# A transformer layer on one core: the query and key split moved behind float32 transposes, operand layout by DMA, and one generated order over all steps

## The diff under test

The order of split and transposes is turned round, and with it the transport. Before, values of q and k came token by token into `pm`, were split into three bf16 pieces each, written in six groups to `parts`, and 32 transposes per step brought the pieces to `QT`. Now q and k alone are loaded to `qk` in float32, two groups of four float32 transposes bring them to PSUM, and there they are split: ScalarE rounds the first piece, VectorE takes the rest (`R1`), GpSimd makes the second and third piece. The three pieces are stored to DRAM (`pieces_d`), and twelve DMAs per step read them back into six groups of 16 rows for each operand. The operands are plain bf16 tensors `QTq` and `QTk` with three buffers in place of two; v is loaded straight into `vext`. The maxima's pieces are transposed in bf16. The placing of the `strips` regions and the cuts of the exponentials change as well. `merge` and `timeline`, one order for each step, are replaced by `schedule`, which models five engines and all 16 steps at once and gives each engine one list; `T` and `SPLIT` of a step come about two steps ahead. The two first steps' transposes and splits lie in the front stage. The scores of the routing are transposed (`ST`) before they are stored to `s_d`.

```diff
...
-def wait_apart(engine, semaphore, value):
-    engine.wait_ge(semaphore, value)
-    if not isinstance(value, int):
-        engine.nop(nofuse=True)
+TERMS = ((0, 2), (0, 1), (0, 0), (1, 0), (2, 0), (1, 1))
+STRIP_AT = (0, 4096, 7680, 0, 4096, 7680, 9216, 10240)
+ROOM = ((1, 3), (1, 4), (1, 7), (0, 0), (0, 1), (0, 2), (0, 2), (0, 2))
+FIRST = ([("T", f, h) for f in range(2) for h in range(2)]
+         + [x for c in range(4) for x in
+            [("C", 0, c, k) for k in range(6)] + ([("MT", 0, c - 1)] if c else []) + [("C", 0, c, k) for k in range(6, 12)]])
+LAG = 0.2
+SOON, LATER, BEHIND = 0.22, 15.0, 3.2
+STEP, PACE = 26.5, 33.0
+TENSOR = {"T": 0.95, "MT": 0.12, "OT": 0.95, "R": 0.12, "S": 0.15, "ST": 0.25}
+VECTOR = {"R1": 0.68, "MT": 0.25, "OT": 0.75, "S": 0.25, "ST": 0.2, "SMAX": 1.2}
+SCALAR = {"P1": 0.6, "OUT": 1.1, "RX": 0.5, "R": 0.25}
+GPSIMD = {"SPLIT": 2.2, "MAX": 1.0, "CAUSAL": 0.72, "RA": 1.6, "S": 2.9, "ROUTES": 1.8}
+SYNC = {"LQK": 2.0, "LV": 0.6, "STORE": 0.6, "LOAD": 2.0, "LM": 0.5, "SA": 0.5, "S_OUT": 0.5, "S_IN": 3.0, "BULK": 4.0}
+LANDS = {"LQK": 9.0, "LV": 8.0, "STORE": 4.0, "LOAD": 8.0, "LM": 2.3, "SA": 6.0, "S_OUT": 2.5, "S_IN": 3.0, "BULK": 12.0}
...
+def schedule():
+    ENGINES = ("Tensor", "Vector", "Scalar", "Pool", "Sync")
+    done, order, now = {}, {e: [] for e in ENGINES}, {e: 0.0 for e in ENGINES}
+    slots = []
+    chains = {
+        ("Tensor", "T"): [("T", f, h) for f in range(2, STEPS) for h in range(2)],
...
+        ("Tensor", "PV"): [("PV", q, kb, h) for q in range(STEPS) for kb, h in PVS],
+        ("Tensor", "OT"): [("OT", q, h) for q in range(STEPS - 1) for h in range(2)],
+        ("Tensor", "R"): [("R", r) for r in range(N_ITERS)],
+        ("Tensor", "S"): [("S", r) for r in range(ROUNDS)],
+        ("Tensor", "ST"): [("ST",)],
+        ("Scalar", "P1"): [("P1", f, h) for f in range(2, STEPS) for h in range(2)],
...
+        ("Sync", "LM"): [("LM", 0, 3)] + [("LM", f, c) for f in range(1, STEPS) for c in range(4)],
+        ("Sync", "SA"): [("SA", q) for q in range(STEPS - 1)],
+        ("Sync", "S_OUT"): [("S_OUT",), ("S_IN",), ("BULK",)],
...
+                              done.get(("landed", ("LM", q, EXPS[j][1][0]))) if EXPS[j][0] == 0 else 0.0)
+            if kind == "PV":
+                _, q, kb, h = x
+                return latest(after(("Pool", ("CAUSAL", q, kb))), done.get(("landed", ("LV", q))),
...
+            if kind == "S":
+                return after(("Vector", x))
+            return after(("Vector", ("SMAX",)))
+        if kind == "LQK":
+            return after(("Tensor", ("T", x[1] - 1, 1)))
+        if kind == "LV":
+            return after(("Tensor", ("PV", x[1] - 2, 7, 1)))
+        if kind == "STORE":
+            return after(("Pool", ("SPLIT", x[1], 1)))
+        if kind == "LOAD":
+            return latest(done.get(("landed", ("STORE", x[1]))),
...
+    def due(engine, x):
+        kind = x[0]
+        if kind == "T":
+            return STEP * (x[1] - 2.5 + 0.24 * x[2])
+        if kind == "C":
+            return STEP * (x[1] - 1.16 + (12 * x[2] + x[3]) / 48)
...
+    def backlog(engine, x, start):
+        taker = {"C": "Vector", "E": "Scalar"}.get(x[0]) if engine == "Tensor" else None
+        return BEHIND * max(0.0, now[taker] - start) if taker else 0.0
+    while any(chains.values()):
+        best = None
+        for engine in ENGINES:
+            choice = []
+            for (of, _), chain in chains.items():
+                if of == engine and chain:
+                    at = ready(engine, chain[0])
+                    if at is not None:
+                        choice.append((at, due(engine, chain[0]), chain))
+            if choice:
+                start = max(now[engine], min(c[0] for c in choice))
+                pick = min((c for c in choice if c[0] <= start + SOON),
+                           key=lambda c: c[1] + LATER * max(0.0, c[0] - start) + backlog(engine, c[2][0], start))
+                if best is None or start < best[0]:
+                    best = (start, engine, pick[2])
+        start, engine, chain = best
+        x = chain.pop(0)
+        start = max(start, ready(engine, x))
+        end = start + takes(engine, x)
+        now[engine] = done[engine, x] = end
+        order[engine].append(x)
+        if engine == "Tensor" and x[0] not in ("E", "PV"):
+            slots.append(x)
+        if engine == "Sync":
+            done["landed", x] = end + LANDS[x[0]]
+    return order, slots, done
...
+    order, slots, _ = schedule()
+    place = {x: (n % FRONT_SLOTS, n // FRONT_SLOTS) for n, x in enumerate(FIRST)}
+    held = [len(FIRST[s::FRONT_SLOTS]) for s in range(FRONT_SLOTS)] + [0] * (MS - FRONT_SLOTS)
+    for n, x in enumerate(slots + [("OT", NQ - 1, h) for h in range(2)]):
+        place[x] = n % MS, held[n % MS] + n // MS
+    for f in range(NQ):
...
         unscale = sb("unscale", [P, NT])
         s_tok = sb("s_tok", [P, NT])
         strips = sb("strips", [P, 10752])
-        QT = sb("QT", [P, 2, 4096])
-        parts = sb("parts", [P, 2, 32 * W])
-        pm = sb("pm", [P, 2, 32, 3 * D])
-        r1 = sb("r1", [P, 32, 2 * D])
+        QTq = sb("QTq", [P, 3, 4096], BF16)
+        QTk = sb("QTk", [P, 3, 4096], BF16)
+        qk = sb("qk", [P, 8, 4, 2 * D])
+        pieces = sb("pieces", [P, 3, 1024], BF16)
+        r1 = sb("r1", [P, 2, 512])
+        sT = sb("sT", [NT, P])
         vext = sb("vext", [P, 2, 32, 32])
         osb = sb("osb", [P, 1024])
         rden = sb("rden", [P, 2, 4, 4])
...
-            def load_pm(i, u):
-                wait_apart(sp, qkv_st[0], 32 * i + 16 * u + 16)
-                wait_apart(sp, qkv_st[1], 32 * i + 16 * u + 16)
-                sp.dma_start(pm[:, u, :, :], pm_rows[bass.ds(2 * i + u, 1)].rearrange("a p n f -> (a p) n f")
-                             ).then_inc(pm_in[u], 16)
-            for i in range(0, FRONT_FROM // 2):
+            def load_qk(f):
+                if f > 0:
+                    s, at = place["T", f - 1, 1]
+                    sp.wait_ge(full[s], at + 1)
                 for u in range(2):
-                    store_qkv(i, u)
...
+            def load_v(q):
+                if q < 2:
+                    sp.wait_ge(dconst, N_DCONST)
+                else:
+                    sp.wait_ge(pv_done, NPV * (q - 1))
+                for u in range(2):
+                    sp.wait_ge(qkv_st[u], 16 * (q + 1))
+                sp.dma_start(vext[:, q % 2, :, 0:D], pm_rows[q:q + 1, :, :, 2 * D:3 * D].rearrange("a p n f -> (a p) n f")
+                             ).then_inc(v_in[q % 2], 16)
+            def store_pieces(f):
+                sp.wait_ge(piece_done, 4 * f + 4)
+                sp.dma_start(pieces_d[f], pieces[:, :, :]).then_inc(pieces_st, 16)
+            def load_pieces(f, part):
+                if part == 0:
+                    sp.wait_ge(pieces_st, 16 * (f + 1))
+                    if f >= 3:
+                        sp.wait_ge(qk_ps, NE * (f - 2))
+                rows = pieces_d[f].rearrange("(c y d) k n -> y k d c n", c=4, y=2)
+                for n in range(4 * part, 4 * part + 4):
+                    y, i = n // len(TERMS), n % len(TERMS)
+                    operand = (QTq, QTk)[y][D * i:D * (i + 1), f % 3, :].rearrange("d (c n) -> d c n", c=4)
+                    sp.dma_start(operand, rows[y, TERMS[i][y]]).then_inc(qk_in[f % 3], 16)
+            def load_m(f, c):
+                s, at = place["MT", f, c]
+                sp.wait_ge(free[s], at + 1)
+                sp.dma_start(QTq[W:W + 3, f % 3, c * 1024:(c + 1) * 1024].rearrange("i (n p) -> i n p", p=P),
                              mT[:, c, :]).then_inc(m_in[c], 16)
-            for t in range(FRONT_FROM, NT):
+            for t in range(NT):
                 store_qkv(t // 2, t % 2)
-                if t == NT - 10:
-                    wait_apart(sp, v_done, 1)
-                    wait_apart(sp, split_done, 5)
-                    load_pm(1, 0)
-                if t in (NT - 6, NT - 4, NT - 2):
-                    load_m(-1, 0, (t - NT + 6) // 2)
-            wait_apart(sp, qkv_done, NT)
-            sp.dma_start(s_d.rearrange("(t p o) -> p t o", p=P, o=1), s_tok[:, :].unsqueeze(2), allow_slow_non_contiguous=True).then_inc(s_st, 16)
-            def store_sa(i, u, where):
+                if t == 4:
+                    load_qk(0)
+                elif t == 6:
+                    load_v(0)
+                elif t == 9:
...
+            def store_s():
+                s, at = place["ST",]
+                sp.wait_ge(free[s], at + 1)
+                sp.dma_start(s_d.rearrange("(t p) -> t p", p=P), sT[:, :]).then_inc(s_st, 16)
+            def load_s():
+                sp.wait_ge(s_st, 16)
...
+            for item in order["Sync"]:
+                if item[0] == "LQK":
+                    load_qk(item[1])
+                elif item[0] == "LV":
+                    load_v(item[1])
+                elif item[0] == "STORE":
```

(200 more changed lines are left out.)

698 lines of the change are left out of this document (300 added, 398 removed), and 4 rows, old and new, of the table EXPS.

## What the kernel has to compute

```python
def _L0_attn_ref(inputs, W_qkv, b_qkv, W_out, b_out):
    x = inputs @ W_qkv + b_qkv                      # 256 -> 768
    x = x.reshape(Bv, HEADS, Sv, -1)                # a plain reshape, heads ahead of tokens
    q, k, v = jnp.split(x, 3, axis=-1)
    qk = jnp.einsum('bhse,bhte->bhst', q, k) * scale
    attn = jax.nn.softmax(qk + mask, axis=-1)
    sa = jnp.einsum('bhst,bhte->bhse', attn, v).reshape(Bv, Sv, -1)
    return sa @ W_out + b_out
# coor_descent_route, 50 times on s = x @ routing_token:
    a = constant - EPS * jax.nn.logsumexp((s + b) / EPS, axis=-1, keepdims=True)
    b = -jax.nn.relu(s + a)
# then top_k of the scores, and
x = x + attention(xn) + light_ffn(xn) + heavy_ffn(chosen rows of xn)
```

## The kernel as it stood

| what | value |
| --- | --- |
| time, median of 3 | 921.78 us |
| profiled execution's own time | 923.62 us |
| its span | 921.8 us |
| mean granted clock of TensorE | 0.958 |
| busy PE, DVE, ACT, POOL | 813.1, 632.2, 473.2, 456.1 us |
| bytes moved by DMA | 56.95 MB in 170858 packets |
| last tile of the front stage copied out | about 139 us |
| outputs of a step copied out (`osb`), steps 1, 2, 14, 15 | 260.46, 297.88, 749.23, 777.29 us |
| end of the 16 steps, begin of the last stages | 778 us |

### One profiled run, no edit

How to read it: one execution, slowest core, us unless ns; L and a number is a source line. 1 busy time by engine, 2 the same in 40 slices (tenths; PEclk the granted TensorE clock), 3 DMA queues, 4 the chain that set the end, 5 groups by cost and what they waited for, 6 DMA issues and landing times.

```text
span 921.8 us, 14758 instructions
## 1 busy us (share of the span) xinstructions
PE 813.1 (88%) x4839; PEld 402.8 (44%) x4839; DVE 632.2 (69%) x1924; ACT 473.2 (51%) x972; POOL 456.1 (49%) x955
## 2 busy tenths in 40 slices
PE   4889983788899999999999999999999978998897
PEld 2455541334343343434434434334444423876465
DVE  5626772576779888898888898988878830263511
ACT  1242332345566676676767766667665646221320
POOL 3391400765753746637446465374654547134322
PEclk9899996797999999999999999999999999998999
DMA  9554423114030220202202112022010131554122
GB/s 287 175 161 149 138 95 53 35 38 97 3 47 3 48 42 8 48 5 45 49 3 48 15 36 47 3 48 44 6 14 4 14 74 33 147 187 133 46 23 23
DMA packets 170858, 56.95 MB, mean 62 GB/s; under 512 B 140448, under 2 KB 165664, under 8 KB 170784
## 3 DMA queue, kind: packets, MB, share of 16 engines
q1 hardware_dynamic: 160992, 52.35, 23.2%
q0 software_dynamic: 1536, 2.10, 1.4%
q10 hardware_dynamic: 8256, 1.57, 0.9%
HBM read 31.09 MB, written 22.04 MB: 58 GB/s over the span
## 4 chain that ended last, share of the span: by engine, by line
PE 56%; DVE 15%; ACT 9%; POOL 9%; issue 4%; DMA 4%; SPq 3%; DVEq 0%; POOLq 0%; ACTq 0%
PE ps L1041 13%; PE ps L986 9%; PE ps L1023 8%; ACT strips L817 7%; DVE ps L1314 6%; PE ps L945 6%; PE ps L978 4%; DVE mx L1317 4%; PE ps L1206 3%; PE ps L1137 3%; PE ps L1219 3%; DMA s_d<-s_tok 2%; PE ps L1095 2%; SPq L574 1%; PE ps L992 1%
## 5 line engine op out<-in xcount | busy, mean ns | idle before, releaser
L817 ACT ACTIVATE strips<-ps 128x512 f32<-128x512 f32 (+2 forms) x624 | 321.9, 577 | 232.6 <-PE ps L1023 228.7
L1314 DVE CUSTOM_DVE_ANT_0 ps<-ps,maskrow 128x128 f32<-128x128 f32 (+3 forms) x512 | 246.3, 503 | 36.1 <-PE ps L986 33.9
L986 PE MATMUL ps<-QT 96*128 96x512 bf16 (+3 forms) x768 | 230.8, 341 | 6.4 <-DVE mx L1314 3.6
L1023 PE MATMUL ps<-QT 99*128 99x512 bf16 (+3 forms) x768 | 216.8, 342 | 11.9 <-DMA QT<-mT 11.6
L1317 DVE TENSOR_REDUCE mx<-ps 128x1 f32<-128x512 f32 x256 | 176.0, 688 | 38.8 <-PE ps L986 37.1
L1041 PE MATMUL ps<-strips,vext 128*32 128x512 f32 (+3 forms) x1536 | 169.4, 515 | 7.5 <-POOL strips L1690 7.5
L1690 POOL TENSOR_SCALAR_AFFINE_SELECT strips<-strips 128x512 f32<-128x512 f32 x128 | 81.1, 636 | 164.7 <-ACT strips L817 164.5
L986 PEld LDWEIGHTS ps<-QT 96*128 96x128 bf16 x768 | 70.8, 98 | 177.0 <-issue 55.2
L1023 PEld LDWEIGHTS ps<-QT 99*128 99x128 bf16 x768 | 75.3, 104 | 73.1 <-ACT strips L817 25.4
L1305 DVE COPY QT<-ps 96x512 f32<-96x512 f32 x128 | 82.4, 677 | 11.8 <-PE ps L978 11.4
L978 PE MATMUL ps<-ident,parts 128*96 128x128 f32 x512 | 75.4, 282 | 5.9 <-DVE mx L1317 3.2
(11 more groups left out here) (163 smaller groups left out, 918.7 us busy)
## 6 DMA issues: line engine op xcount, KB each, us to landing
qkv_d<-shared SPq DMA_DIRECT2D x32, 384.0 KB, 2.3
pm<-qkv_d SPq DMA_DIRECT2D x14, 768.0 KB, 8.0
sa_d<-pmo SPq DMA_DIRECT2D x16, 256.0 KB, 5.5
QT<-sa_d SPq DMA_DIRECT2D x8, 512.0 KB, 5.2
pm<-in_L_attn_inputs SPq DMA_DIRECT2D x8, 512.0 KB, 6.0
out<-QT SPq DMA_DIRECT2D x8, 512.0 KB, 3.3
strips<-in_L_attn_inputs SPq DMA_DIRECT2D x1, 2304.0 KB, 17.0
xrT<-xT SPq DMA_DIRECT2D x16, 128.0 KB, 2.4
```

Source lines behind the costliest of these rows:

```text
L817: nc.scalar.activation(dst, src, ACT.Exp, scale=SCALE).then_inc(exp_done, 1)
L986: mm = pe.matmul(psM[:, s, 0:n], QTb[0:W, fu, c * 1024 + qb * P:c * 1024 + (qb + 1) * P, 0], QTb[0:W, fu, c * 1024 + k0:c * 1024 + k0 + n, ...
L1023: mm = pe.matmul(psE[:, (NE * u + j) % ES, k * n:(k + 1) * n], QTb[0:W + 3, u, c * 1024 + kb * P:c * 1024 + (kb + 1) * P, 1], QTb[0:W + 3, ...
L1314: nc.vector.tensor_tensor_reduce(psM[:, s, 0:n], psM[:, s, 0:n], maskrow[:, 512 - n:512], 1.0, MASKED, ALU.add, ALU.max, acc).then_inc(fre ...
```

## A guess before measuring

TensorE and VectorE were taken to bound the attention steps together. Savings of 55 us (steady steps), 32 us (their beginning) and 6 us (last step and front stage) sum to 93 us: 921.8 to about 829 us, range 797 to 866.

## Timing with the edit

Faster: a run takes 7.4% less time than it did.

| | before | after |
| --- | --- | --- |
| time, median | 921.14 us (4 runs) | 851.89 us (4 runs, 850.04 to 854.14) |
| ratio, with 95% interval | | 0.9259 (0.9217 to 0.9301) |
| span of the profiled execution | 921.8 us | 848.8 us |
| busy PE, DVE, ACT, POOL | 813.1, 632.2, 473.2, 456.1 us | 760.0, 574.5, 422.6, 358.2 us |
| bytes moved by DMA, packets | 56.95 MB, 170858 | 94.29 MB, 250985 |

A forecast was written before the change was run, and what follows sets the result against it.

The forecast's parts named there:

- the term of the steps: Thirteen steady attention steps, each shorter by 4.2 us, were to give 55 us.
- The size of a step: One attention step was to go from 37.4 us to 33.2 us, with VectorE working 29.0 us of it.
- An order over all steps may save a little more.: In the steady steps, with plain bf16 operands, a little more of TensorE's time: 33.2 us taken, not 33.4.
- The beginning of the steps: Transposed score store (15.96 us before), no step 1 transposes in step 0, search rounds spread out: 32 us less expected.
- The front stage: The stage before the attention steps; together with the last step it was to give 6 us less.
- beside the path: Added store, twelve piece loads and smaller q, k, v packets on DMA queues were expected off the path, up to two steps ahead.
- The strongest way to the other side: Maxima and pieces come late in every step, holding up fixed-order engines: 39.5 us a step, about 940 us; slower 0.06.

## Looking back

### Why the prediction held, and where its sum was off

The prediction said 829 us, in a range of 797 to 866; 851.89 us was measured. The sign and the main mechanism, work taken from TensorE and VectorE in the steps, were right. The saving was put at 93 us, about 23 us too large, and one of its terms had the wrong sign. That the term of the steps came out near its size is in part luck.

**The main cause.** The kernel is faster because work went away from TensorE and VectorE in the attention steps, where both are nearly full (TensorE 78.25 and VectorE 69.86 of 80 us in the changed kernel). With six groups of four float32 transposes and a 96x512 copy put back into each of 14 steps, the changed kernel took 921.73 us, ratio 1.0008 (0.9993 to 1.0023): all of the gain was gone. With the transposes put back but copies of one column only it took 884.53 us. So TensorE's part is worth about 33 us and VectorE's about 37 us. This is what the generated order gives with and without that work; other orders were not tried.

The rest of the change was not without effect; it comes out at nearly nothing. The spans by stretch, with the changed kernel that has all the removed work put back in the last column:

| stretch | before, us | changed, us | changed, work put back, us |
| --- | --- | --- | --- |
| start to the last projection copied | 139.0 | 167.8 | 171.4 |
| to the outputs of step 1 | 121.3 | 84.4 | 79.4 |
| steps 2 to 13 | 449.7 | 406.0 | 471.9 |
| steps 14 and 15 | 67.2 | 45.6 | 51.6 |
| from there to the end | 144.5 | 145.0 | 144.9 |

With the same work in them, the new kernel loses 32.4 us in the front stage and 22.2 us in the steady steps, and wins 41.9 us at the beginning of the steps and 15.6 us in the last two.

**The size of a step.** The prediction took VectorE's 4.0 us off each step, kept 4.4 us of waits beside 29.0 us of work, and came to 33.2 us. In steps 2 to 13 of the kernel after, VectorE is busy for 29.1 us of 33.8 and idle for 4.8, as in the kernel before (32.7 us of 37.5). The estimate of 0.7 us for the new subtraction measured 681 ns. The term was 55 us for 13 steps at 4.2; at the measured 3.65 it is 47 us, 43.7 of it in steps 2 to 13.

But the wait beside VectorE's work is no constant. With the transposes alone put back, VectorE had 0.7 us more to do and the step grew by 2.4 us; its idle time rose to 6.5 us. With all the removed work put back, VectorE's work was 33.0 us, the idle time 6.3 us and the step 39.3 us. So taking the work away brought 5.5 us a step, because TensorE's 2.6 us count too, and the rest of the change cost 1.8 us a step. The forecast 4.2 lies near the measured 3.65 because it left out both, and they partly cancel. What costs the 1.8 us no run shows.

**"An order over all steps may save a little more."** No run shows a gain from it in the steady steps: with the work put back a step took 39.3 us, against 37.5 of the kernel before with its order per step. The last steps did get shorter: steps 14 and 15 took 45.6 us and not 67.2. With the removed work put back they still took 51.6 us, so 6.0 of these 21.6 us are the removed work and 15.6 are not. The threshold search's last comparison on GpSimd starts at 566.5 us, where it was 767.3, and the last routing product's weights load at 608.6, where it was 770.1; with the removed work put back they start at 554.4 and 594.6. The two last steps no longer carry those chains. That this makes the 15.6 us is read from the traces; no run spread out the chains alone.

**The beginning of the steps.** Forecast 32 us, measured 36.9 us to the outputs of step 1. None of it is the removed work, for with that put back the stretch was 79.4 us and not 84.4. The transposed store of the scores alone, in the kernel before, brought the outputs of step 1 16.5 us earlier, and 10.7 us of the whole time (ratio 0.9873, 0.9834 to 0.9913): the scores reached VectorE at 147.4 us and not at 162.1. Part of this is TensorE's clock. In the kernel before, TensorE stood nearly idle behind that store, the granted clock was 0.50 to 0.51 (1.2 GHz) from 145 to 165 us, and 0.80 over the stretch; in the kernel after it was 0.91. How much of the stretch the clock cost was not taken apart. What remains beyond the store fits the search rounds, which stood close together there and now are spread out, and step 1's transposes, which lie in the front stage; these two were not run alone.

**The front stage: the step that failed.** The prediction put the last step and the front stage together at 6 us less. The last steps gave 21.6 us, of which a regular part belongs to the term of the steps, but the front stage became 28.8 us longer, and this ate most of the beginning's gain. All of that delay is there by the sixteenth tile: the fifteenth projection is copied at 87.4 us and not at 71.2, 16.2 us late, and the sixteenth at 105.8 and not at 77.0, 28.8 us late. Two parts were in the diff and were overlooked.

```profile
87.40 1.01 DVE L1240 SCALAR_TENSOR_TENSOR shared<-ps,unscale,shared 128x768 f32<-128x768 f32 x1
...
105.81 1.01 DVE L1240 SCALAR_TENSOR_TENSOR shared<-ps,unscale,shared 128x768 f32<-128x768 f32 x1
```

First, a fill of three rows by 12,288 bf16 ones on VectorE before the first statistics. It takes 10.3 us. With it cut in six and moved behind the projections of tiles 8 to 13, the kernel took 845.96 us, 6 us less, and the span was 8.0 us shorter; the fifteenth projection was copied 7.7 us earlier and the last 5.6. The fill's cost follows the length of the row and not the bytes or partitions. The timeline of the changed kernel (start us, us, ...):

```profile
1.29 1.76 DVE L1207 MEMSET vext<- 128x2048 f32 x1 [1.29 <-PEq L1714]
...
5.88 10.30 DVE L1210 MEMSET QTk<- 3x12288 bf16 x1 [2.62 <-issue]
```

Six times the elements took 5.9 times as long, with one partition in 43 and half the bytes each, and each sixth of it, 3x2048 bf16, took the 1.76 us of the 128x2048 float32. The Trainium skill, in "VectorE: DVE Perf Modes", section "Zero memsets can be issued as uint32 (trn2)", says that a memset takes one cycle per element whatever its type. The traces agree that the type makes no difference, at 0.84 to 0.86 ns an element.

Second, the pieces' way through DRAM. The prediction had the new DMAs "beside the path", because in the attention steps they run ahead by up to two steps. That holds there: the share rose to 0.72 and the steps still went by the engines. But in the front stage nothing runs ahead, and its own stores and copies need the same DMA engines. The gap between the projections copied before and after the first piece loads is 18.4 us (from 87.4 to 105.8). In it a copy of transposed x takes 9.0 us, where the median in the kernel before is 2.4. It costs the clock as well: TensorE is idle from 90 to 95 us, the granted clock is 0.50 to 0.51 (1.2 GHz) from 90 to 100 us and 0.62 in the next 5, and the eight products behind the wait take 5.50 us, where eight such took 2.59 us in the kernel before at clock 1.00. From the chains of waits, the kernel before first (start us, us, what):

```profile
65.62 2.59 PE ps L945 x8
...
97.75 5.50 PE ps L946 x8
```

With the copies of transposed x on another queue the gap was 15.3 us, and TensorE waited for the pieces; with the first pass three tiles later as well it was 12.8 us, and VectorE waited 10.5 us for the store of projections. Whoever needs a DMA in those ten microseconds waits, whichever of the two queues it is on: a copy of transposed x on the other queue still took 6.4 us. The Trainium skill, in "DMA: Bandwidth & Descriptors", section "Issuing engines are not separate DMA queues", says that DMAs of all issuing engines run on the same 16 DMA engines and interleave there, and that spreading the issue saves only time of issuing; the hole of 15.3 us that was left agrees. While the pieces are read back, 133 GB/s are moved, where the store of the same pieces ran in a stretch of 396 GB/s. What the piece loads cost in all was not measured by leaving them out; the kernel with the other queue won 7 us of 852, the one with the later first pass as well 3 us. Of the 16.2 us before the hole, the fill accounts for 7.7; the other 8.5 were not taken apart.

Each of these loads writes 16 partitions in rows of 2 KB. The Trainium skill, in "SBUF — State Buffer", section "Door 1: The DMA port swizzle (why `[64,N]` ≈ `[32,N]`)", says that a DMA's rate depends on how many of 16 ports its partitions reach, four partitions in a row to one; 16 aligned partitions reach four. From its 435 GB/s for all ports that gives 109 GB/s for such a load, an estimate from that page. The measured 133 GB/s, with other transfers in it, lie near. But six loads to different blocks of partitions overlap there, and no run changed the partitions, so this cause is not shown.

**The strongest way to the other side.** The prediction's way to a slower time was that maxima and pieces come late in every step, at 39.5 us a step. They did not: in the whole changed kernel, TensorE's products of the second pass sat idle for the loads of the maxima for 3.1 us in all, and TensorE is busy for 78.25 of 80 us of the steps.

### What to carry to other kernels

Where two engines are both over 85% busy and hand work to each other through a few buffers, count what is taken from each: here, put back one after the other, both came back almost in full. Put the old work into the new kernel as well and compare stretch by stretch: here the new arrangement alone lost 54.6 us in two stretches and won 57.5 us in two others, which the total hides. A round trip through DRAM that is free in a steady loop with two steps of lead has no lead in the stage that fills the loop, so read that stage's DMA share apart. And read every new line ahead of the first data for its row length: a fill of three partitions can cost more than one of 128.

### What the runs showed of the hardware that was not expected

- A fill's time on VectorE goes with the elements in a row alone: 1.76 us for 128x2048 float32 and for 3x2048 bf16, 10.3 us for 3x12288 bf16.
- The DMA engines were busy for 90% or more in most slices both at 133 GB/s, while 2 KB rows were read into blocks of 16 partitions, and at 396 GB/s, in the stretch of the store of the same pieces. The busy share does not tell the rate.
- A store of 4096 single elements of 4 bytes (16 KB) took 15.96 us to land; the same scores in 32 rows of 512 bytes took 1.9 us.
- A wait of TensorE costs beyond itself: behind the hole in the front stage eight products took 5.50 us with the clock at 0.50 to 0.62, and 2.59 us elsewhere at 1.00.
- Full copies in place of copies of one column, six a step, gave VectorE 3.2 us more work (683 less 151 ns each) and made the step 3.1 us longer (39.3 less 36.3 us), though TensorE was busy for 77 of 80 us without them.
